# Conditioned residual kernel: one pair of the ring of x loads in three transfers

## The chip, the cores and the metric

The kernel runs on one core of one Trainium2 chip. The metric is the device time of one execution in microseconds (us), less is better. Before the change, three runs gave 353.43, 354.18 and 355.0 us, median 354.18.

## What is computed

x is a float32 array of 128 batches, each 128 channels by 1024 columns. Two layers follow one another, and each adds to x a product with a weight matrix that is looked up per batch:

```python
x = x + einsum('bct,bcd->bdt', x, W0[cond0])              # W0: 200 x 128 x 128
x = x + einsum('bct,bcd->bdt', x, W1[cond1]) + bias[cond1][:, :, None]   # W1: 8 x 128 x 128, bias: 8 x 128
```

Every batch of x (512 KB) is read once and written once, 128 MB in all; the rest is small.

## The kernel before

The kernel multiplies the two layers' matrices first. With J = I + W1 it forms, for each batch, M = W0ᵀ-product with J plus J (lines 226 and 303), and then one product of M with x gives the whole result but for the bias (line 243). TensorE writes it to PSUM in two halves of 512 columns; VectorE adds the bias to the left half (line 311, `left`), ScalarE to the right one (line 335, `right`), and both write over x in the same buffer `xy`, from where the pair is stored.

The host lays x out in 64 pairs of batches, `x[pair, channel, batch, column]`, so that a channel's row of a pair is 8 KB in one piece. The buffer `xy` is a ring of RING = 8 slots, one pair each, 1 MB: 128 partitions (channels) of two batches of 1024 columns. The 64 pairs go through it in ROUNDS = 8 rounds.

Three queues set the order of the work:

- SyncE issues all loads. For each slot it issues the two W0 matrices of the pair LEAD = 2 further on (`load_w0`, line 125, and `load_one`, line 115; a matrix that an earlier batch already brought is skipped by a condition), then waits until the slot's old pair is stored (`stored[s]`, line 158), and issues the pair's load (`load_x`, line 133). One transfer brings 128 rows of 8 KB and adds to `x_loaded[s]`. Only the very last pair is loaded in four pieces (line 170).
- TensorE runs through `results` (line 230) for the first batch of a pair, `product` (line 219) for the next pair, and `results` for the second batch. The wait for `x_loaded[s]` stands before the first batch alone (line 235).
- ScalarE issues the stores (`store`, line 338), one of 1 MB per pair, when both halves of both batches are written. The last pair is stored in four pieces, two of them by SyncE (line 176).

GpSimd picks the matrices of each pair out of their homes (`pick`, line 182). Loads and stores are issued by two different engines and are carried by the core's 16 DMA engines.

Of the kernel before, what the change touches and what calls it, by code (L numbers as in the profile page):

```python
# [11 lines left out]
def conditioned_residual_kernel(nc, x, cond0, cond0_col, cond0_twice, cond1_twice, bias_t, w0_t, w1, out):  # L12
# [11 lines left out]
    NP, C, KP, T = x.shape  # L24
# [5 lines left out]
    RING = 8  # L30
# [5 lines left out]
    HALF = T // 2  # L36
    MB = 2
    YB = 2
    assert PAIRS % RING == 0 and HALF <= 512 and RING % MB == 0 and ROUND_B % YB == 0

    x_v = x.rearrange("n c k t -> n c (k t)")
# [2 lines left out]
    with ExitStack() as ctx:  # L44
        def sb(name, shape, dt=F32):
            return ctx.enter_context(nc.sbuf_tensor(name, shape, dt))

        def sem(name):
            return ctx.enter_context(nc.semaphore(name))


        xy = sb("xy", [C, RING, PAIR, T])
# [19 lines left out]
        home_less_b = sb("home_less_b", [B, 1])  # L72
        y_ps = ctx.enter_context(nc.psum_tensor("y_ps", [D, YB, 2, HALF], F32))
        m_ps = ctx.enter_context(nc.psum_tensor("m_ps", [C, MB, 512], F32))
# [12 lines left out]
        x_loaded = [sem(f"x_loaded{s}") for s in range(RING)]  # L87
        w0_loaded = [sem(f"w0_loaded{s}") for s in range(RING)]
        stored = [sem(f"stored{s}") for s in range(RING)]
        last_x_loaded = [sem(f"last_x_loaded{n}") for n in range(2 * PAIR)]  # L90
        last_stored = sem("last_stored")
        eye_cleared = sem("eye_cleared")
# [6 lines left out]
        y_ready = sem("y_ready")  # L99
        left_out = [sem(f"left_out{s}") for s in range(YB)]  # L100
        right_out = [sem(f"right_out{s}") for s in range(YB)]

        def half(h):
            return slice(h * HALF, (h + 1) * HALF)
# [3 lines left out]
        @block.sync  # L108
        def _(sp):
            def words_of(words):  # L110
                return nc.values_load_multi_w_load_instructions(  # L111
                    words, engines=(mybir.EngineType.SP,),
                    skip_runtime_bounds_check_because="each word is checked against its own range below")[1]

            def load_one(b, s, i, needed):
                sp.dma_start(w0_home[:, bass.ds(b, 1), :].rearrange("k b c -> k (b c)"),  # L116
                             w0_t[bass.ds(nc.s_assert_within(i, 0, N0 - 1), 1), :, :].rearrange("n k c -> (n k) c"),  # L117
                             cond=needed).then_inc(w0_loaded[s], 16)

            def load_w0_first(s):  # L120
                words = words_of(first_words[0:1, s * PAIR:(s + 1) * PAIR])
                for k in range(PAIR):
                    load_one(s * PAIR + k, s, words[k], None)

            def load_w0(r, s):

                sp.wait_ge(w0_loaded[s], r * (PAIR * 16))
                b = r * ROUND_B + s * PAIR
                words = words_of(load_words[0:1, bass.ds(b, PAIR), :].rearrange("o b f -> o (b f)"))
                for k in range(PAIR):  # L130
                    load_one(b + k, s, words[2 * k], nc.s_assert_within(words[2 * k + 1], 0, 1))  # L131

            def load_x(r, s):
                sp.dma_start(xy[:, s, :, :].rearrange("c k t -> c (k t)"),  # L134
                             x_v[bass.ds(r * RING + s, 1), :, :].rearrange("n c f -> (n c) f"))\
                  .then_inc(x_loaded[s], 16)


            sp.dma_start(first_words[:], cond0[:, 0:ROUND_B]).then_inc(first_loaded, 16)
            sp.dma_start(load_words[:].rearrange("o b f -> o (b f)"), cond0_twice).then_inc(cond0_loaded, 16)  # L140
            for s in range(LEAD):
                load_x(0, s)
            sp.wait_ge(first_loaded, 16)
            for s in range(LEAD):
                load_w0_first(s)
            for s in range(LEAD, RING):
                load_w0_first(s)
                load_x(0, s)


            sp.wait_ge(home_ready, 2)
            for s in range(LEAD):
                load_w0(1, s)
            with sp.Fori(1, ROUNDS - 1) as r:
                for s in range(RING):
                    load_w0(*((r, s + LEAD) if s + LEAD < RING else (r + 1, s + LEAD - RING)))

                    sp.wait_ge(stored[s], r * 16)
                    load_x(r, s)

            for s in range(RING - 1):
                if s + LEAD < RING:
                    load_w0(ROUNDS - 1, s + LEAD)
                sp.wait_ge(stored[s], (ROUNDS - 1) * 16)
                load_x(ROUNDS - 1, s)

            sp.wait_ge(stored[LAST], (ROUNDS - 1) * 16)
            for k in range(PAIR):
                for h in range(2):
                    sp.dma_start(xy[:, LAST, k, half(h)], x[NP - 1, :, k, half(h)])\  # L170
                      .then_inc(last_x_loaded[2 * k + h], 16)
            for k in range(PAIR):

                b = LAST * PAIR + k
                sp.wait_ge(left_out[b % YB], (ROUNDS - 1) * (ROUND_B // YB) + b // YB + 1)
                sp.dma_start(out[NP - 1, :, k, half(0)], xy[:, LAST, k, half(0)]).then_inc(last_stored, 16)

            sp.wait_ge(last_stored, 2 * PAIR * 16)
# [38 lines left out]
        @block.tensor  # L217
        def _(pe):
            def product(r, s, first=False):

                pe.wait_ge(picked, r * RING + (s + 1))
                if not first or s >= MB:

                    pe.wait_ge(m_ready[s % MB], r * (RING // MB) + s // MB)
                for k in range(PAIR):
                    last = nc.tensor.matmul(m_ps[:, s % MB, k * D:(k + 1) * D], w0_pick[:, s, k, :],  # L226
                                            j_pick[:, s, k, 0:D], start=True, stop=True)
                last.then_inc(product_ready, 1)

            def results(r, s, k, first=False, last=False):  # L230

                b = s * PAIR + k
                if k == 0:
                    if not last:
                        pe.wait_ge(x_loaded[s], r * 16 + 16)
                    pe.wait_ge(m_ready[s % MB], r * (RING // MB) + (s // MB + 1))
                for h in range(2):
                    if last:
                        pe.wait_ge(last_x_loaded[2 * k + h], 16)
                    if not first or b >= YB:  # L240

                        pe.wait_ge((left_out, right_out)[h][b % YB], r * (ROUND_B // YB) + b // YB)
                    nc.tensor.matmul(y_ps[:, b % YB, h, :], m_sb[:, s, k, :], xy[:, s, k, half(h)],  # L243
                                     start=True, stop=True).then_inc(y_ready, 1)


            pe.wait_ge(eye_ready, 1)
            pe.wait_ge(home_step, 4)
            nc.tensor.matmul(home_ps[0:1, 0:B], home_less_b[:], eye[:], start=True, stop=True)\  # L249
              .then_inc(home_turned, 1)  # L250


            product(0, 0, first=True)
            for s in range(1, RING):
                results(0, s - 1, 0, first=True)
                product(0, s, first=True)
                results(0, s - 1, 1, first=True)
            with pe.Fori(1, ROUNDS) as r:
                results(r - 1, LAST, 0)
                product(r, 0)  # L260
                results(r - 1, LAST, 1)
                for s in range(1, RING):
                    results(r, s - 1, 0)
                    product(r, s)
                    results(r, s - 1, 1)
            for k in range(PAIR):
                results(ROUNDS - 1, LAST, k, last=True)
# [129 lines left out]
```

## Time and profile before

| | before |
|---|---|
| runs, us | 353.43, 354.18, 355.0 (median 354.18) |
| the profiled execution's own time, us | 351.59 |
| its span, first to last instruction, us | 349.8 |
| TensorE / VectorE / ScalarE / GpSimd busy | 79% / 36% / 28% / 20% |
| bytes moved, mean rate | 140.87 MB, 403 GB/s |
| HBM read / written | 76.09 MB / 67.11 MB |

The profile comes from one execution. Of its time, 1.8 us lie outside the span. In the rows further down, a window's line gives its start and end, its length, each engine's busy time with the number of instructions, then the clock granted to TensorE (1.00 is full), the DMA share (the mean busy share of the 16 DMA engines; it can come out a little over 1, since a packet's record overlaps the next one's) and the rate. In the page's second part each digit is a fortieth of the span, in tenths.

### The profile page before, as it was taken

The numbers are of one execution on the slowest core, as the hardware profiler recorded it, in microseconds if no ns is written. First come the engines' busy times: TensorE is split into PE (matmuls) and PEld (weight loads), VectorE is DVE, ScalarE is ACT, GpSimd is POOL, SyncE is SP. The second block draws the span as 40 slices with busy tenths as digits, with TensorE's granted clock in tenths as the row PEclk, the third lists the DMA queues.
The fourth block names the chain that finished last, engine by engine and source line by source line (L and its number), as shares of the span: only waits on it lengthen the run. The fifth ranks groups of instructions, "written<-read, shape, count | busy, mean of one in ns | idle before, by whom it ended". The sixth has DMA issues, their size and how long they took to land.

```text
span 349.8 us, 5415 instructions
## 1 busy us (share of the span) xinstructions
PE 275.1 (79%) x770; PEld 131.7 (38%) x770; DVE 126.6 (36%) x207; ACT 96.9 (28%) x135; POOL 68.9 (20%) x264
## 2 busy tenths in 40 slices
PE   0079999679878879769769769988599589769883
PEld 0044455234333435335324325434255245324441
DVE  1214454324433434334334324443144324333441
ACT  0023335213332313413333312522034213213322
POOL 1053221112212213113112213130222111113100
PEclk9999999989999989998999987999699989989999
DMA  4999999999999999999999999999999999999966
GB/s 180 372 402 406 343 415 412 423 419 419 418 420 425 423 422 418 422 420 418 423 424 422 421 423 423 425 426 420 425 421 424 424 423 426 422 423 416 418 253 248
DMA packets 33886, 140.87 MB, mean 403 GB/s; under 512 B 3924, under 2 KB 16726, under 8 KB 17750
## 3 DMA queue, kind: packets, MB, share of 16 engines
q1 hardware_dynamic: 23044, 73.61, 52.5%
q10 hardware_dynamic: 10834, 67.18, 46.1%
q14 instruction: 7, 0.06, 0.0%
q8 instruction: 1, 0.02, 0.0%
HBM read 76.09 MB, written 67.11 MB: 409 GB/s over the span
## 4 chain that ended last, share of the span: by engine, by line
SPq 43%; DMA 33%; PE 11%; issue 9%; ACT 1%; DVE 1%; ACTq 1%; POOLq 0%; POOL 0%; DVEq 0%
DMA xy<-x 22%; SPq L116 16%; SPq L134 14%; PE y_ps L243 9%; DMA out<-xy 8%; SPq L111 6%; SPq L131 4%; DMA w_sb<-w 3%; SPq L117 3%; PE m_ps L226 2%; ACT xy L335 1%; SPq L170 1%; DVE j_all L296 0%; POOLq L186 0%; ACTq L349 0%
## 5 line engine op out<-in xcount | busy, mean ns | idle before, releaser
L243 PE MATMUL y_ps<-xy,m_sb 128*128 128x512 f32 x512 | 252.7, 627 | 52.5 <-DMA xy<-x 51.6
L243 PEld LDWEIGHTS y_ps<-xy,m_sb 128*128 128x128 f32 x512 | 94.0, 200 | 160.1 <-issue 119.7
L311 DVE TENSOR_SCALAR xy<-y_ps,j_pick 128x512 f32<-128x512 f32 x128 | 96.1, 751 | 153.3 <-PE y_ps L243 153.3
L335 ACT ACTIVATE xy<-y_ps,j_pick 128x512 f32<-128x512 f32 x128 | 87.9, 687 | 224.5 <-PE y_ps L243 222.4
L193 POOL COPY w_pick<-w_home 128x128 f32 x128 | 37.5, 293 | 259.7 <-issue 259.7
L226 PEld LDWEIGHTS m_ps<-j_pick,w_pick 128*128 128x128 f32 x256 | 42.9, 211 | 45.7 <-issue 34.1
L226 PE MATMUL m_ps<-j_pick,w_pick 128*128 128x128 f32 x256 | 43.1, 295 | 10.6 <-POOL j_pick L195 10.6
L303 DVE TENSOR_TENSOR m_sb<-m_ps,j_pick 128x256 f32<-128x256 f32 x64 | 27.2, 424 | 53.2 <-PE m_ps L226 53.2
L195 POOL COPY j_pick<-j_all 128x129 f32 x128 | 37.8, 295 | 0.0
L335 ACT ACT_TABLE_LOAD x7 | 9.0, 1283 | 25.2 <-POOL j_pick L195 19.9
L249 PE MATMUL home_ps<-eye,home_less_b 128*1 128x128 f32 x2 | 0.6, 394 | 7.6 <-DVE home_less_b L280 7.6
L249 PEld LDWEIGHTS home_ps<-eye,home_less_b 128*1 128x1 f32 x2 | 0.1, 80 | 7.6 <-issue 7.6
L296 DVE TENSOR_TENSOR j_all<-w_sb,eye 128x128 f32<-128x128 f32 x8 | 1.7, 285 | 2.5 <-DMA w_sb<-w 2.5
L273 DVE CAST cond_f<-cond_col_sb 128x1 f32<-128x1 int32 x1 | 0.2, 155 | 6.3 <-DMA cond_col_sb<-cond_col 6.3
L291 DVE COPY j_all<-bias_sb 128x8 f32<-128x8 f32 x1 | 0.2, 174 | 3.0 <-DMA bias_sb<-bias_t 3.0
L284 DVE TENSOR_SCALAR pick_words<-home_ps 1x128 int32<-1x128 f32 x1 | 0.3, 280 | 0.8 <-PE home_ps L249 0.8
L201 POOL TENSOR_SCALAR_AFFINE_SELECT eye<-eye 128x128 f32<-128x128 f32 x1 | 0.3, 292 | 0.2 <-POOL eye L199 0.2
L278 DVE TENSOR_TENSOR same_batch<-same,batch_less_b 128x128 f32<-128x128 f32 x1 | 0.3, 291 | 0.0
L275 DVE TENSOR_SCALAR same<-cond_rows,cond_f 128x128 f32<-128x128 int32 x1 | 0.3, 286 | 0.0
L280 DVE TENSOR_REDUCE home_less_b<-same_batch 128x1 f32<-128x128 f32 x1 | 0.3, 286 | 0.0
L287 DVE TENSOR_TENSOR load_words<-home_ps,batch_less_b 1x128 int32<-1x128 f32 x1 | 0.3, 268 | 0.0
L199 POOL MEMSET eye<- 128x128 f32 x1 | 0.2, 204 | 0.3 <-POOLq L376 0.3
(6 smaller groups left out, 0.7 us busy)
## 6 DMA issues: line engine op xcount, KB each, us to landing
xy<-x SPq DMA_DIRECT2D x63, 1024.0 KB, 22.0
out<-xy ACTq DMA_DIRECT2D x63, 1024.0 KB, 9.0
w_home<-w_t SPq DMA_DIRECT2D x128, 64.0 KB
xy<-x SPq DMA_DIRECT2D x4, 256.0 KB, 25.1
w_sb<-w ACTq DMA_DIRECT2D x1, 512.0 KB, 11.7
out<-xy SPq DMA_DIRECT2D x2, 256.0 KB, 3.4
out<-xy ACTq DMA_DIRECT2D x2, 256.0 KB, 3.6
cond_rows<-cond ACTq DMA_DIRECT2D x1, 64.0 KB, 4.0
```

The source lines that it names most:

```text
L111: return nc.values_load_multi_w_load_instructions(words, engines=(mybir.EngineType.SP,), skip_runtime_bounds_check_because="each word is c ...
L116: sp.dma_start(w0_home[:, bass.ds(b, 1), :].rearrange("k b c -> k (b c)"), w0_t[bass.ds(nc.s_assert_within(i, 0, N0 - 1), 1), :, :].rearra ...
L117: w0_t[bass.ds(nc.s_assert_within(i, 0, N0 - 1), 1), :, :].rearrange("n k c -> (n k) c"),
L131: load_one(b + k, s, words[2 * k], nc.s_assert_within(words[2 * k + 1], 0, 1))
L134: sp.dma_start(xy[:, s, :, :].rearrange("c k t -> c (k t)"), x_v[bass.ds(r * RING + s, 1), :, :].rearrange("n c f -> (n c) f"))\
L193: nc.gpsimd.tensor_copy(w0_pick[:, s, k, :], w0_home[:, bass.ds(home, 1), :].rearrange("k b c -> k (b c)"))
L195: last = nc.gpsimd.tensor_copy(j_pick[:, s, k, :], j_all[:, bass.ds(i, 1), :].rearrange("c n d -> c (n d)"))
L226: last = nc.tensor.matmul(m_ps[:, s % MB, k * D:(k + 1) * D], w0_pick[:, s, k, :], j_pick[:, s, k, 0:D], start=True, stop=True)
L243: nc.tensor.matmul(y_ps[:, b % YB, h, :], m_sb[:, s, k, :], xy[:, s, k, half(h)], start=True, stop=True).then_inc(y_ready, 1)
L303: nc.vector.tensor_tensor(m_sb[:, s, :, :], m_ps[:, s % MB, 0:PAIR * D].rearrange("c (k d) -> c k d", k=PAIR), j_pick[:, s, :, 0:D], ALU.a ...
L311: nc.vector.tensor_scalar(xy[:, s, k, half(0)], y_ps[:, b % YB, 0, :], j_pick[:, s, k, D:D + 1], None, ALU.add).then_inc(left_out[b % YB], 1)
L335: nc.scalar.activation(xy[:, s, k, half(1)], y_ps[:, b % YB, 1, :], ACT.Identity, bias=j_pick[:, s, k, D:D + 1]).then_inc(right_out[b % YB ...
```

## The change

In slot 3 of the ring, in all eight rounds, the pair is no longer loaded by one transfer of 128 rows of 8 KB. Three transfers take its place: the first batch with 128 rows of 4 KB, then channels 0 to 119 of the second batch (120 rows of 4 KB), then channels 120 to 127 (8 rows of 4 KB). The last two have semaphores of their own, for which TensorE waits before the second batch. The other seven slots stay as they were, and so does every byte that is moved.

```diff
+    SPLIT = 3
+    MOST = C - C // 16
...
+        most_loaded = sem("most_loaded")
+        rest_loaded = sem("rest_loaded")
...
             def load_x(r, s):
+                if s == SPLIT:
+                    pair = x[bass.ds(r * RING + s, 1), :, :, :]
+                    sp.dma_start(xy[:, s, 0, :], pair[:, :, 0, :].rearrange("n c t -> (n c) t"))\
+                      .then_inc(x_loaded[s], 16)
+                    sp.dma_start(xy[0:MOST, s, 1, :], pair[:, 0:MOST, 1, :].rearrange("n c t -> (n c) t"))\
+                      .then_inc(most_loaded, 16)
+                    sp.dma_start(xy[MOST:C, s, 1, :], pair[:, MOST:C, 1, :].rearrange("n c t -> (n c) t"))\
+                      .then_inc(rest_loaded, 16)
+                    return
                 sp.dma_start(xy[:, s, :, :].rearrange("c k t -> c (k t)"),
...
+                if k == 1 and s == SPLIT:
+                    pe.wait_ge(most_loaded, r * 16 + 16)
+                    pe.wait_ge(rest_loaded, r * 16 + 16)
```

On SyncE's queue, inside the loop over the rounds, the place between the W0 loads of pair 5 and those of pair 6 reads before (a DMA row gives target, source, rows and elements of a row; `stored3` is the semaphore of slot 3's store):

```order
L116 DMA w_home<-w_t 128x128
L134 ISA [waits stored3]
L134 DMA xy<-x 128x2048
L111 ISA [waits w0_loaded6]
L111 TENSOR_LOAD load_words
```

and with the change:

```order
L120 DMA w_home<-w_t 128x128
L140 ISA [waits stored3]
L140 DMA xy<-x 128x1024
L142 ISA
L142 DMA xy<-x 120x1024
L144 ISA
L144 DMA xy<-x 8x1024
L115 ISA [waits w0_loaded6]
L115 TENSOR_LOAD load_words
```

One transfer has become three, all behind the same wait, and the W0 loads of pair 6 stand behind all three.

On TensorE's queue, in round 0, the two batches of pair 3 with the product of pair 4 between them read before:

```order
L243 MATMUL y_ps<-xy,m_sb 128x512 [waits left_out0,m_ready1,x_loaded3]
L243 MATMUL y_ps<-xy,m_sb 128x512 [waits right_out0]
L226 MATMUL m_ps<-j_pick,w_pick 128x128 [waits m_ready0,picked]
L226 MATMUL m_ps<-j_pick,w_pick 128x128
L243 MATMUL y_ps<-xy,m_sb 128x512 [waits left_out1]
```

and with the change:

```order
L259 MATMUL y_ps<-xy,m_sb 128x512 [waits left_out0,m_ready1,x_loaded3]
L259 MATMUL y_ps<-xy,m_sb 128x512 [waits right_out0]
L239 MATMUL m_ps<-j_pick,w_pick 128x128 [waits m_ready0,picked]
L239 MATMUL m_ps<-j_pick,w_pick 128x128
L259 MATMUL y_ps<-xy,m_sb 128x512 [waits left_out1,rest_loaded,most_loaded]
```

`x_loaded3` now stands for the first batch alone, and the second batch's first matmul carries two waits more. The order of the matmuls is the same.

## Rows read from the trace of the kernel before

**Rows 1.** The page: span, engines, and the DMA line by slices.

```profile
span 349.8 us, 5415 instructions
...
PE 275.1 (79%) x770; PEld 131.7 (38%) x770; DVE 126.6 (36%) x207; ACT 96.9 (28%) x135; POOL 68.9 (20%) x264
...
DMA  4999999999999999999999999999999999999966
```

**Rows 2.** Windows of the middle, 40 us each.

```profile
core 0: us, PE busy (x) PEld busy (x) DVE busy (x) ACT busy (x) POOL busy (x), PEclk, DMA share, GB/s
40.00:80.00 40.00, 34.52 (x104) 17.22 (x103) 16.16 (x25) 12.65 (x18) 6.47 (x25) 0.96 1.02 415
160.00:200.00 40.00, 33.17 (x98) 15.35 (x97) 16.15 (x25) 12.81 (x18) 8.49 (x32) 1.00 1.02 421
280.00:320.00 40.00, 33.31 (x88) 15.98 (x89) 14.10 (x22) 9.62 (x14) 7.19 (x28) 0.91 1.02 423
```

**Rows 3.** TensorE's waits: total us, times, longest.

```profile
PE y_ps L243 <- DMA xy<-x: 51.6, 31, 3.9
PE m_ps L226 <- POOL j_pick L195: 10.6, 1, 10.6
PE home_ps L249 <- DVE home_less_b L280: 7.6, 1, 7.6
```

**Rows 4.** Line 134, the load of a pair: from issue to landing.

```profile
L134 SPq DMA_DIRECT2D xy<-x x63: 339/424/4049, 1.5 to 311.6; - x63
...
DMA to landing us min/median/max: 6.7/22.0/29.7
```

**Rows 5.** Windows of the tail, columns as in rows 2.

```profile
334.50:337.50 3.00, 2.04 (x5) 0.68 (x4) 0.79 (x2) 0.69 (x1) 0.00 (x0) 1.00 0.31 130
336.00:336.50 0.50, 0.00 (x0) 0.00 (x0) 0.00 (x0) 0.45 (x1) 0.00 (x0) 1.00 0.20 82
340.00:342.50 2.50, 2.50 (x6) 0.76 (x4) 1.49 (x2) 0.69 (x1) 0.00 (x0) 1.00 0.11 43
341.00:341.50 0.50, 0.50 (x2) 0.19 (x1) 0.00 (x0) 0.50 (x1) 0.00 (x0) 1.00 0.06 25
```

**Rows 6.** The end of the chain of waits: start, length, what.

```profile
317.96 25.84 DMA xy<-x
343.80 0.04 issue
343.84 2.00 PE y_ps L243 x4
345.84 0.02 issue
345.86 0.69 ACT xy L335
```

**Rows 7.** TensorE's timeline in the tail, in brackets the idle time before.

```profile
331.58 1.98 PE L243 MATMUL y_ps<-xy,m_sb 128*128 128x512 f32 x4 [1.45 <-DMA xy<-x]
...
336.69 1.96 PE L243 MATMUL y_ps<-xy,m_sb 128*128 128x512 f32 x4 [0.96 <-DMA xy<-x]
...
343.84 1.98 PE L243 MATMUL y_ps<-xy,m_sb 128*128 128x512 f32 x4 [1.32 <-DMA xy<-x]
```

**Rows 8.** The page: packets in all, and the two queues (loads q1, stores q10).

```profile
DMA packets 33886, 140.87 MB, mean 403 GB/s; under 512 B 3924, under 2 KB 16726, under 8 KB 17750
...
q1 hardware_dynamic: 23044, 73.61, 52.5%
q10 hardware_dynamic: 10834, 67.18, 46.1%
```

**Rows 9.** SyncE's queue around 170 us: start and length of issues.

```profile
168.81 0.34 SPq L134 DMA_DIRECT2D xy<-x  x1
171.33 1.66 SPq L116 DMA_DIRECT2D w_home<-w_t  x2
173.19 2.94 SPq L134 DMA_DIRECT2D xy<-x  x1
```

## The prediction, made before the result was known

> **What bounds the kernel now.** I read the page first, then the tail in windows, the chain of waits, and the issues of the two queues.
>
> The span is 349.8 us and TensorE is busy for 79% of it, VectorE for 36%, ScalarE for 28% [rows 1]. None of them is full. The DMA line of the page stands at 9 from the second slice on, and the windows of the middle show a DMA share of 1.02 in each of three stretches of 40 us, at 415 to 423 GB/s [rows 1, 2]. (A share a little over 1 is what sixteen engines give when each starts a packet as the one before it ends.) So the kernel moves bytes as fast as its DMA engines take them. The waits say the same: TensorE stood 51.6 us for loads of x, in 31 waits, and for hardly anything else after the start [rows 3]. A load of a pair lands 22.0 us (median) after its issue while it needs a few when the queue is short (the shortest took 6.7 us) [rows 4]: it stands in a queue that is never empty.
>
> The tail shows something that the averages hide. Between 340 and 342.5 us the DMA share is 0.11, and in the half microsecond from 341.0 it is 0.06, which is one engine of sixteen (1/16 = 0.0625). From 334.5 to 337.5 us it is 0.31, and at 336.0 it is 0.20, about three engines of sixteen [rows 5]. Yet the last load of x, issued at 317.96, lands only at 343.80, and the chain that ended last is that load, then 2.00 us of matmuls and a ScalarE pass of 0.69 us [rows 6]. TensorE waits three times there, each time for x, until 331.58, 336.69 and 343.84 [rows 7]. All engines got the same number of rows, so **one DMA engine is slower than the rest** and has fallen behind over the whole run; two others are behind by less. A load is only done when its slowest engine is done. The fast engines could work ahead in their queue until nothing was left, and then stood idle. How far: in the 2.5 us at 0.11 one engine is full (1.02 of 1.76), so each of the other fifteen is idle for about 2.4 us. In the 3.0 us at 0.31 three are full (3.06 of 4.96), so each of the other thirteen is idle for about 2.6 us. Those thirteen thus have 5.0 us to spare and the next two slowest 2.4 us. Which engine is the slow one no view shows.
>
> **The change, part by part.** The price of a packet comes from the two queues: 23044 packets and 73.61 MB took 52.5% of sixteen engines' span, that is 0.525 x 16 x 349.8 = 2938 us, and 10834 packets and 67.18 MB took 46.1%, 2580 us [rows 8]. Two equations of the form packets x a + MB x b give a = 10 ns for a packet and b = 36.8 us per MB. A row of 8 KB costs 311 ns by this and one of 4 KB 161 ns (an estimate: no row of 4 KB is in this trace). The page gives 17750 packets under 8 KB of 33886, so the rest, 16136 or about 126 loads and stores of 128 rows, are one packet per row of 8 KB [rows 8].
>
> 1. Slot 3, first batch: 128 rows of 4 KB. The slot's rows of 8 KB become two of 4 KB. Each engine has 8 rows of 8 KB per load; they become 16 packets, 8 more x 10 ns x 8 rounds = 0.64 us on each engine. Two more completions per round on each engine, at most 2 x 10 ns x 8 = 0.16 us. Sum **0.8 us** on each engine.
>
> 2. Slot 3, second batch: 120 rows, then 8. I take it that a transfer is dealt in equal shares of whole rows, to as many of the sixteen engines as divide its rows. For 128 rows that is 8 to each. 120 is not a multiple of 16 but of 15, so 15 engines get 8 rows and one gets none; the last 8 rows go one each to eight engines. Eight engines thus carry a ninth row: 8 rounds x 161 ns = 1.3 us, **2.1 us** with the 0.8. Seven keep their 8 rows: 0.8 us. **One engine is relieved** of 8 rows in each of 8 rounds: 64 x 161 ns = 10.3 us less, some 9.6 us in all. That is far more than the 5.0 us by which the slowest is behind. The trace of before has only transfers of 128 rows of this size, so it does not show the dealing. [...] The order listing of the change confirms only the shapes.
>
> 3. SyncE's queue: two more DMA issues per round, behind the same wait for the stored slot. A free issue takes 0.34 us and those that take up to 2.94 us are held by a full queue [rows 9]. 2 x 0.34 x 8 = 5.4 us of SyncE's time. I put it at nothing: the load it delays is queued 22.0 us ahead [rows 4]. Were that cover gone, 0.7 us per round would come through, 5.4 us in all. Behind them in the queue stand the W0 loads of pair 6, as far ahead.
>
> 4. TensorE: the first batch of pair 3 may start once its own half is in; the second waits for two semaphores in place of none. TensorE has already issued the product of pair 4 when it comes to that wait, so nothing that others need is queued behind it; the wait ends no later than the whole load ended before. I put gain and cost at nothing, since in the ring DMA sets the pace, and slot 3 is four pairs before the end.
>
> So the sum depends on who was slow. If it is the relieved engine, the end moves to the next slowest. They had 2.4 us of idle time in the tail and get 0.8 to 2.1 us more work: a gain of 0.3 to 1.6 us if they alone set the end. The thirteen others had 5.0 us and pay 0.8: a gain of 4.2 us if the two catch up. I take the middle of 0.3 and 4.2, **2.2 us**, because the timed runs lie 2.6 us above the profiled one (354.18 against 351.59) and the arrears may be larger there. From the profiled execution's 351.6 that gives 349.4, and from the median 354.2 it gives **352.0 us**.
>
> [...] First the row: with 64 KB loads of W0 mixed in all through the ring, the DMA share stays at 1.02 [rows 2]; no gap opens between small transfers. [...]
>
> **The rivals.**
>
> *A, forecast: the slowest engine is the one that the 120 rows skip.* For it: one engine stands out, and one gets relief. [...] Chance 0.55; gain 0.3 to 4.2, so 350.0 to 353.9, likeliest 352.0.
>
> *B, the slowest is one of the seven that keep their rows.* It gets 0.8 us more: 355.0. Chance 0.12.
>
> *C, slower: the slowest is one of the eight with a ninth row.* It has no idle time to absorb anything [rows 5], so the whole 2.1 us reach the end: 356.3. It decides from the point where an engine with a ninth row is less than 2.1 us behind the slowest in arrears; the next two are 2.4 us away from it, so even in A it is near. For it: eight engines of sixteen are of this kind, and there are three laggards to fall among them. Chance 0.21.
>
> *D, the 15 engines get in each other's way.* Engines that hold other rows than usual may write into the same part of the memory. At worst a row of 4 KB takes twice 161 ns: 64 x 161 ns = 10.3 us, all against A's gain; with a third of it, 3.4 us, the time is 355.4. Nothing in the trace of before speaks for or against it. Chance 0.07. [...]
>
> *E, the dealing stays even* (7.5 rows on average, nobody skipped): only 0.8 us, 355.0. Chance 0.05.
>
> **How the numbers follow.** A measurement of this kernel can tell about 0.5%, 1.8 us, from no change. A gives more than that in three cases of four: 0.40 faster, 0.13 within, 0.02 slower. B 0.10 within, 0.02 slower. C, with 2.1 us just over the bound, 0.05 within and 0.16 slower. D 0.01, 0.02, 0.04. E 0.04 and 0.01. Sum: 0.41 faster, 0.34 within, 0.25 slower. The range runs from 348.9, which is A's upper gain of 4.2 with part of the 2.6 us by which the timed runs may lag more, to 356.9, C with a little of D. Below it I leave 0.05, above it 0.12. A's own range is 348.9 to 353.9.
>
> **What would show it.** The page after has 8 x 128 more packets and about as many bytes. Right: the stretches of the tail with a share of 0.06 are gone or shorter, the last load of x lands 2 us or more earlier and the time from issue to landing of the last loads falls. C or B: the same lone engine, its stretch longer by 1 to 2 us. D: a lower GB/s at a share of 1.02 all through the ring. The 120-row load itself should land no later than the 8-row one. A share under 1 in the middle would refute the whole reading.

## The result, and the profile after

The change made the kernel slower. Four runs of it gave a median of 364.73 us (362.42 to 365.62) against 353.81 us (353.13 to 355.0) of before: a ratio of 1.0332, with a 95% interval of 1.0292 to 1.0372, so 3.3% by the ratio; the medians lie 10.9 us apart, 3.1%. Ratios with an interval, here and below, leave out runs that lie over 1.5% above the fastest of their kernel, while medians are of all runs. The forecast was 352.0 us in a range of 348.9 to 356.9.

The page of the profiled execution after, its parts 1 to 3 (columns as in [rows 1] and [rows 8]):

```profile
span 362.5 us, 5463 instructions
...
PE 277.2 (76%) x770; PEld 131.8 (36%) x770; DVE 126.7 (35%) x207; ACT 97.0 (27%) x135; POOL 68.9 (19%) x264
...
DMA  4999999999999999999999999999999999999966
...
DMA packets 35094, 140.87 MB, mean 389 GB/s; under 512 B 4108, under 2 KB 16910, under 8 KB 19982
...
q1 hardware_dynamic: 24252, 73.61, 53.6%
q10 hardware_dynamic: 10834, 67.18, 44.9%
```

The compute engines do the same work as before, within 2.1 us on TensorE. The DMA engines are again busy from the second slice to the tail, they move the same 140.87 MB, and they take longer over it. The sum of both queues is (0.536 + 0.449) x 16 x 362.5 = 5713 us of engine time, where [rows 8] gave 2938 + 2580 = 5518 us: 195 us more, or 12.2 us on each of the sixteen. The span grew by 12.7 us. Packets alone don't explain it: 1208 more at the 10 ns of the prediction are 12 us in all, 0.8 us on each engine. What is left, some 183 us, is rows that take longer. (The last digit of a share is worth about 6 us in such a sum, and three profiles with almost the same DMA work, of before and of the two tries at its tail below, differ by 30 us: 5507 to 5537.) The stores' queue, whose packets are the same ones as before, grew by only 24 us; the loads' queue grew by 171 us.

The short packets tell how many engines took part. There are 184 more under 512 B (4108 against the 3924 of [rows 8]), 23 per round. If each engine that carries a transfer ends its share with one short packet, slot 3 had 16 of them per round before and has 16 + 15 + 8 = 39 now, which is 23 more. Sixteen in all three transfers would give 32 more. (The first try at the tail below has two transfers of 128 rows fewer than before and 32 short packets fewer, 3892.) So the 120 rows went to fifteen engines and the 8 rows to eight, as the prediction took it. Which fifteen, the counts don't say.

The same stands in the windows. From 80 to 280 us, before:

```profile
80.00:280.00 200.00, 164.12 (x461) 77.43 (x459) 74.35 (x116) 59.63 (x83) 41.32 (x156) 0.95 1.02 422
```

and after (columns as in [rows 2]):

```profile
80.00:280.00 200.00, 160.51 (x436) 75.92 (x435) 70.11 (x109) 56.59 (x78) 39.30 (x148) 0.92 1.02 404
```

The DMA share is 1.02 in both, and the rate fell from 422 to 404 GB/s, by 4.3%. The engines are no less busy; a byte takes longer on the average. That is what the prediction had named as the mark of its rival D.

The tail after, windows, and the end of the chain of waits:

```profile
344.00:345.00 1.00, 0.15 (x1) 0.15 (x2) 0.00 (x0) 0.25 (x1) 0.00 (x0) 1.00 0.42 174
349.00:350.00 1.00, 0.01 (x1) 0.04 (x1) 0.00 (x0) 0.69 (x1) 0.00 (x0) 1.00 0.05 20
353.00:355.00 2.00, 2.00 (x6) 0.95 (x5) 0.75 (x1) 0.69 (x1) 0.00 (x0) 1.00 0.09 36
```

```profile
333.74 23.36 DMA xy<-x
357.09 0.04 issue
357.14 1.14 PE y_ps L259 x2
```

The lone engine of [rows 5] is still there, at 349 us and nearly so from 353 to 355 us. In [rows 6] the last load landed at 343.80 us; here at 357.09. TensorE still waits most for x, 61.9 us in place of the 51.6 of [rows 3]:

```profile
PE y_ps L259 <- DMA xy<-x: 61.9, 33, 4.6
```

The two larger parts of slot 3's load, as the page's last part has them (count, size, median us to landing), were as far ahead as other loads, so SyncE's extra issues were covered (that the long issues of [rows 9] are held by a full queue is my reading; those rows show only that an issue took 0.34 us and another 2.94):

```profile
xy<-x SPq DMA_DIRECT2D x55, 1024.0 KB, 22.2
...
xy<-x SPq DMA_DIRECT2D x8, 512.0 KB, 23.2
xy<-x SPq DMA_DIRECT2D x8, 480.0 KB, 25.0
```

### The profile page after: what moved, and what is told of

Read it like the earlier page. It is cut to its first block, busy times and chain, and to the rows that moved or that the text cites. A ratio compares the mean times of both kernels' runs of the same rounds, so it can differ in the third digit from the quotient of the medians.

```text
span 362.5 us, 5463 instructions
## 1 busy us (share of the span) xinstructions
PE 277.2 (76%) x770; PEld 131.8 (36%) x770; DVE 126.7 (35%) x207; ACT 97.0 (27%) x135; POOL 68.9 (19%) x264
## 2 busy tenths in 40 slices
DMA packets 35094, 140.87 MB, mean 389 GB/s; under 512 B 4108, under 2 KB 16910, under 8 KB 19982
## 3 DMA queue, kind: packets, MB, share of 16 engines
q1 hardware_dynamic: 24252, 73.61, 53.6%
## 4 chain that ended last, share of the span: by engine, by line
SPq 50%; DMA 31%; issue 10%; PE 5%; ACT 1%; DVE 1%; ACTq 1%; POOLq 0%; POOL 0%; DVEq 0%
DMA xy<-x 21%; SPq L120 16%; SPq L147 11%; DMA out<-xy 7%; SPq L115 7%; PE y_ps L259 4%; SPq L144 4%; SPq L135 4%; SPq L121 4%; DMA w_sb<-w 3%; SPq L142 2%; SPq L183 1%; SPq L140 1%; PE m_ps L239 1%; ACT xy L351 1%
## 5 line engine op out<-in xcount | busy, mean ns | idle before, releaser
L259 PE MATMUL y_ps<-xy,m_sb 128*128 128x512 f32 x512 | 254.8, 632 | 63.0 <-DMA xy<-x 61.9
L351 ACT ACT_TABLE_LOAD x7 | 9.0, 1283 | 25.1 <-POOL j_pick L208 19.8
## 6 DMA issues: line engine op xcount, KB each, us to landing
xy<-x SPq DMA_DIRECT2D x4, 256.0 KB, 22.8
```

The lines of the kernel that those rows point to most:

```text
L351: nc.scalar.activation(xy[:, s, k, half(1)], y_ps[:, b % YB, 1, :], ACT.Identity, bias=j_pick[:, s, k, D:D + 1]).then_inc(right_out[b % YB ...
```

## Experiments on the split itself

Three theories stood against each other: **crossing** (an engine writes into the same part of the memory as another one, and rows slow down), **unevenness** (the ninth row and the empty engine), and **small rows and more transfers**. How crossing has the rows dealt to the engines is a supposition of mine: no view shows which engine writes which channel.

**Two transfers of 128 rows.** The change with nothing split by channels:

```diff
-                    sp.dma_start(xy[0:MOST, s, 1, :], pair[:, 0:MOST, 1, :].rearrange("n c t -> (n c) t"))\
-                      .then_inc(most_loaded, 16)
-                    sp.dma_start(xy[MOST:C, s, 1, :], pair[:, MOST:C, 1, :].rearrange("n c t -> (n c) t"))\
-                      .then_inc(rest_loaded, 16)
+                    sp.dma_start(xy[:, s, 1, :], pair[:, :, 1, :].rearrange("n c t -> (n c) t"))\
+                      .then_inc(most_loaded, 16)
```

> Slot 3 is loaded by two transfers of 128 rows of 4 KB, one per batch; nothing is split by channels. Three theories for the 10.9 us that the change added. P, crossing: a transfer of fewer than 128 channels is dealt to the engines in blocks of neighbouring channels, so that engines write where other engines write, and rows take up to twice as long; here no such transfer is left, so P expects before + 0.8 us for the smaller rows, within 0.5% of before. U, unevenness: the ninth row on eight engines and the empty sixteenth; here each has 8 rows, so also about +0.8. S, small rows and more transfers: most of the 10.9 us stays, at least +7.

Measured: 353.18 us against 351.75, a ratio of 1.0031 (0.9997 to 1.0066). The window and the queues:

```profile
80.00:280.00 200.00, 165.90 (x459) 80.73 (x459) 73.26 (x115) 59.11 (x82) 40.00 (x151) 0.92 1.02 422
```

```profile
q1 hardware_dynamic: 24196, 73.61, 52.9%
q10 hardware_dynamic: 10834, 67.18, 45.9%
```

The rate is back at 422 GB/s, with almost as many packets as the change has (24196 on the loads' queue against 24252). The queues sum to (0.529 + 0.459) x 16 x 350.5 = 5541 us, 22 us over before or 1.4 us on each engine (a tenth of a per cent in the shares is 0.35 us of this). Small rows cost no more than about what the prediction's 0.8 us said, and most of the 10.9 us comes from the split by channels.

**112 channels and 16; 64 and 64.** Both give every engine the same number of rows, if all sixteen share each transfer; their pages show 256 more packets under 512 B than before (4180), which is 32 per round, so they do:

```diff
-    MOST = C - C // 16
+    MOST = C - C // 8
```

> As the change, but 112 channels and then 16. Both numbers divide by 16, so each engine gets 7 rows and 1 row and the load is as even as before. U expects the cost to go: +0.8 to +1 us. P expects it to stay, since the blocks of neighbours still cross: +8 to +14 us, with the rate in the middle of the run at 390 to 410 GB/s at a DMA share of 1.02. S expects the same as the change, +11.

```diff
-    MOST = C - C // 16
+    MOST = C // 2
```

> As the change, but 64 channels and then 64: 4 rows for each engine in either transfer, even again. U: +1 us. S: +11 as the change. P: each transfer writes only half of the memory's channels with all sixteen engines, two of them on each part at all times, where 120 rows did so in part; so at least as much as the change, +11 to +20 us.

Measured: 359.84 us for 112 and 16, a ratio of 1.0223 (1.0192 to 1.0253); 363.01 us for 64 and 64, a ratio of 1.0330 (1.0288 to 1.0372), both against 351.75. So an even dealing costs 8 and 11 us by the medians. Unevenness can't be the bulk of the change's 10.9 us. It may be a part: the change was not run again beside these two, and the four runs of before beside it (353.13 to 355.0) lie high among the thirteen here (351.47 to 355.88), so a difference of 2 or 3 us between the change and 112 and 16 is not resolved. The windows of 112 and 16, then of 64 and 64:

```profile
80.00:280.00 200.00, 161.23 (x447) 75.72 (x445) 72.03 (x112) 57.27 (x79) 39.70 (x149) 0.95 1.02 410
```

```profile
80.00:280.00 200.00, 160.78 (x443) 76.80 (x442) 70.58 (x111) 57.27 (x79) 39.47 (x148) 0.93 1.02 410
```

410 GB/s in both at a full DMA share, between the 422 and the 404. The whole expectation for 64 and 64 was met at its lower end: twice the crowding that I had reckoned with at 64 channels did not show as more time than 120 and 8 took.

**Two slots split.** `SPLIT = (3, 6)`, with semaphores for each slot.

> The change made in slots 3 and 6 in place of slot 3 alone. If the cost comes per transfer (P or S), twice the dose gives about twice the cost, +18 to +24 us. U, by arrears of the slowest engine alone, gives +4 us (2 x 2.1). If the cost of one slot was a single disturbance of the ring's order that a second one does not repeat, it stays near +11.

Measured: 374.87, 375.55, 380.91 and 384.06 us against 351.75. The two lower ones, which the rule of the first section leaves in, lie 23.5 us over it. The window shows 395 GB/s:

```profile
80.00:280.00 200.00, 159.32 (x427) 75.80 (x426) 68.20 (x106) 53.71 (x76) 38.23 (x144) 0.90 1.02 395
```

Twice the dose costs a little over twice the 10.9 us. The cost comes with every such transfer and is no single disturbance.

**The small transfer alone.** Slot 3 by two transfers of 128 rows, and one extra load of the last 8 channels in each round:

```diff
+                    if not isinstance(r, int) or r:
+                        sp.wait_ge(probed, r * 16)
+                    sp.dma_start(probe_sb[MOST:C, :], x[0, MOST:C, 1, :]).then_inc(probed, 16)
```

> Slot 3 by two transfers of 128 rows, as in the first run of this study, and behind them one extra load of 8 rows of 4 KB per round at channels 120 to 127, into a buffer that nobody reads. It adds the change's small transfer and the ninth row without the 120-row transfer. If the 120 rows cross, the small one adds only its own row and some crowding, +1.3 to +4 us over the run with two transfers, and at least 6 of the change's 10.9 us belong to the 120 rows. [...]

Measured: 354.71 us against 351.81, a ratio of 1.0071 (1.0042 to 1.0100). The kernel without the extra load stood at 1.0031, so the small transfer and its ninth row cost about 1.4 us (0.0040 x 352), near the 1.3 us of a ninth row. The two intervals together leave some 1.6 us either way, so it isn't clear of nothing either. The rate stays up:

```profile
80.00:280.00 200.00, 164.23 (x452) 78.69 (x451) 72.42 (x113) 58.25 (x81) 39.31 (x148) 0.91 1.02 421
```

This run has three transfers for slot 3 in each round, as the change has, so the number of transfers isn't the cause either. Most of the 10.9 us belong to the 120 rows.

## Experiments on the place of a write

The direct test of crossing leaves the kernel before as it is and adds loads that nobody reads. All read the same rows of x; only the channels that they write differ. Two loads of 8 rows of 8 KB per round write channels 0, 4, ... 28 in the first run and channels 64, 68, ... 92 in the second. In both, 128 more packets than before are under 512 B (4052 against 3924), 8 for each load, which fits 8 rows dealt one each to eight engines. Two loads are then 2 x 8 x 311 ns = 5.0 us of work on each of those eight, and four are 10.0 us, an estimate from the prediction's price of a row. "Owners" in the expectations are the engines that the crossing theory supposes for a channel in transfers of 128 rows. No view shows an engine's channels, nor that the same eight engines carry the loads wherever these write.

```diff
+    PROBE = 3
+    AT = slice(0, 32, 4)
...
+                if s == PROBE:
+                    if not isinstance(r, int) or r:
+                        sp.wait_ge(probed, r * 32)
+                    for i in range(2):
+                        sp.dma_start(probe_sb[AT, i, :], x_v[i, 0:8, :]).then_inc(probed, 16)
```

> The kernel before with two extra loads of 8 rows of 8 KB after slot 3's load in each round, into a buffer that nobody reads, at channels 0, 4, 8, ... 28. [...] Expected: no slowed rows, +5 us if the slowest engine is among the eight, +0 to +2.6 us if it is among the other eight (those are up to 2.4 to 5 us ahead in the tail). Unevenness as the cause of the change's 10.9 us would want more than +11 here, since this is twice and more of the ninth rows' load.

> [...] Only the place of the write differs from the run at channels 0 to 28. Crossing: both the extra rows and the owners' rows are slowed, each by up to its own length, so 2 to 6 us more than at channels 0 to 28. Unevenness or the number of transfers: the same time as there.

Measured: 359.02 us (1.0134, 1.0067 to 1.0200) at channels 0, 4, ... 28, and 360.57 us (1.0202, 1.0135 to 1.0268) at channels 64, 68, ... 92, both against 352.09. The intervals overlap: by itself inconclusive. From 80 to 280 us the rate was 419 and 412 GB/s at a share of 1.02. So the dose was doubled (`for i in range(4)`), and a third place was added.

> The kernel before with four extra loads of 8 rows of 8 KB after slot 3's load in each round, at channels 0, 4, ... 28: twice the dose of the run with two at the same channels. Work on eight engines: 4 x 8 x 311 ns = 10.0 us. Crossing: rows go to their engine's own part, so the cost is this work at most, +8 to +10 us.

> The same four loads at channels 64, 68, ... 92. Same engines, rows and bytes. Crossing: +3 to +8 us over the run at channels 0 to 28, and 10 to 20 GB/s less in the middle of the run at a DMA share of 1.02. If the place of the write does not matter: the same time as there within 1%.

> The same four loads at eight neighbouring channels, 0 to 7. [...] Crossing: the longest of the three, +12 to +40 us. [...]

| four extra loads of 8 rows per round, at channels | median us | ratio to before (351.81) |
|---|---|---|
| 0, 4, ... 28 | 363.75 | 1.0313 (1.0240 to 1.0387) |
| 64, 68, ... 92 | 372.44 | 1.0569 (1.0498 to 1.0640) |
| 0 to 7 | 378.17 (371.54 to 380.27) | no interval |

The first two are clear of noise. The same rows, bytes and number of transfers cost 11.0 us at one set of channels and 20.0 at the other (by the ratios), and the intervals don't meet. **The time of a load depends on which channels it writes.** Loads of 128 rows write channels 64 to 92 too, and the kernel before moves 422 GB/s with them, so those channels are not slow in themselves; that it is the pairing of engine and channel is the likeliest reading, but no view shows which engine wrote what.

The packed loads, at channels 0 to 7, are not set apart from those at 64 to 92. Their four runs spread from 371.54 to 380.27 us, and the lowest, 19.7 us above before and the only one within 1.5% of the fastest, lies among those of 64 to 92 (368.63 to 374.25). That is within the 12 to 40 us that I gave; no run shows the price of a row that its upper end stands on, and that they would be the longest of the three is not shown.

Three more parts of the expectations did not hold. The difference of 9.0 us is a little over the 3 to 8 expected. The rate in the middle hardly differs between the first two, 413 and 410 GB/s. And the first place was to have no slowed rows, yet its rate is below the 422 of before at a full share:

```profile
80.00:280.00 200.00, 161.76 (x446) 76.97 (x445) 71.23 (x111) 57.26 (x79) 39.30 (x148) 0.93 1.02 413
```

```profile
80.00:280.00 200.00, 164.32 (x441) 78.71 (x440) 70.08 (x109) 54.88 (x77) 39.29 (x148) 0.89 1.01 410
```

The loads' queues say the same, first place, then second:

```profile
q1 hardware_dynamic: 23556, 75.71, 53.5%
q1 hardware_dynamic: 23556, 75.71, 53.4%
```

With spans of 362.5 and 366.9 us these are 3103 and 3135 us of engine time, 165 and 197 us over the 2938 of before. The 256 extra rows at 311 ns are 80 us of it. So even at channels 0, 4, ... 28 some 80 us are slowed rows, where crossing as I had it allows none, and the 11.0 us there are not only the 10.0 us of work on eight engines.

The two places that the runs tell apart, at 363.75 and 372.44 us, stand in the order that crossing gives. The runs don't show which engines carried the extra loads, and they don't show that the 120 rows lose their time in this way: fifteen engines also share out the reading of x in another way than sixteen, and no run separates the reading side from the writing side there.

## Experiments on the slowest engine

The forecast rested on the slowest engine being the one that gets relief. To find it, the two extra loads per round were cut to fewer rows: n rows at channels 0, 4, ... give 5.0 us of work (2 x 8 x 311 ns) to the n lowest engines, if rows are dealt one to an engine from the lowest number, which is my assumption. The edit for seven rows, and likewise for the others:

```diff
-    AT = slice(0, 32, 4)
+    AT = slice(0, 28, 4)
...
-                        sp.dma_start(probe_sb[AT, i, :], x_v[i, 0:8, :]).then_inc(probed, 16)
+                        sp.dma_start(probe_sb[AT, i, :], x_v[i, 0:7, :]).then_inc(probed, 16)
```

> The run with two extra loads of 8 rows at channels 0, 4, ... 28 again, with more rounds, as the base of the next two: +4 to +7 us. It has 5.0 us of work more on the first eight engines, if rows are dealt one each from the lowest number.

> The same with 7 rows, at channels 0, 4, ... 24: engine 7 (counted from 0) gets nothing more, engines 0 to 6 get 5.0 us as before. If engine 7 is the slowest, its arrears hide 2.4 us or more of this and the cost falls to +0 to +2.6 us. If the slowest is among engines 0 to 6, the cost stays as with 8 rows. If it is among 8 to 15, both are +2.6 at most.

> The same with 4 rows, at channels 0, 4, 8, 12: only engines 0 to 3 get 5.0 us more. If the slowest is one of them, +4 to +7 us; if not, 0 to +2.6 us.

> The run with two extra loads per round, now of 6 rows, at channels 0, 4, ... 20: engines 0 to 5 get 5.0 us more. Eight and seven rows cost 1.2 to 1.4%, four rows nothing, so the slowest engine should be 4, 5 or 6. If it is 6, the cost now falls to 0 to +2.6 us; if it is 4 or 5, it stays at +4 to +7 us.

> The same with 5 rows, at channels 0, 4, ... 16: engines 0 to 4. +4 to +7 us only if the slowest is engine 4; 0 to +2.6 us if it is 5 or 6.

Eight, seven and four rows ran on one chip, six and five on another.

| rows of the extra loads | median us | ratio to before (352.29; last two rows 351.40) |
|---|---|---|
| 8 | 357.07 | 1.0115 (1.0074 to 1.0155) |
| 7 | 357.86 | 1.0143 (1.0100 to 1.0187) |
| 4 | 352.95 | 1.0010 (0.9980 to 1.0040) |
| 6 | 357.18 | 1.0152 (1.0102 to 1.0203) |
| 5 | 359.05 | 1.0188 (1.0137 to 1.0239) |

Four rows cost nothing that can be told, five cost 6.6 us (4.8 to 8.4). The short packets bear out one row per engine: 80 more than before under 512 B with five rows (4004), 64 with four (3988), which is 2 x 8 x 5 and 2 x 8 x 4. Which engines these are, the counts don't say. By the dealing that the experiment assumes, the first chip's slowest engine is then among numbers 4 to 6 (counted from 0) and the second chip's among 0 to 4; it is number 4 only if it is the same one on both. Were the slowest an engine above 7, five to eight rows should cost 2.6 us at most, and they cost 4.1 to 6.6. By the same dealing it is not engine 7 (counted from 0) either: seven rows, which leave that one out, cost 5.0 us and eight rows 4.1.

Another reading stays open, and the windows rather speak for it: that loads which write channel 16 are dear, whoever carries them. From 80 to 280 us, with 4, 5, 6, 7 and 8 rows:

```profile
80.00:280.00 200.00, 167.32 (x460) 80.59 (x461) 73.84 (x115) 58.63 (x81) 40.37 (x152) 0.91 1.02 422
80.00:280.00 200.00, 161.91 (x457) 76.84 (x456) 73.03 (x114) 58.64 (x81) 40.68 (x152) 0.95 1.02 416
80.00:280.00 200.00, 164.53 (x459) 78.22 (x458) 73.44 (x115) 58.66 (x81) 39.75 (x150) 0.93 1.02 417
80.00:280.00 200.00, 166.23 (x459) 78.03 (x458) 73.28 (x115) 58.65 (x81) 41.93 (x157) 0.94 1.02 419
80.00:280.00 200.00, 164.06 (x447) 78.81 (x445) 72.03 (x112) 57.95 (x80) 39.62 (x148) 0.91 1.02 416
```

With four rows the rate is that of before; from five on it is 1% lower at the same share, the mark of slowed rows. A late engine alone would leave the others idle and lower the share, as it does in the tail (0.06 at 341.0 us in [rows 5]). The step is small, though: the earlier run with eight rows at the same channels had 419. Four rows at channels that include 16 would have told the two apart and were not run.

The tails don't decide it either. A stretch with one busy engine is there with five rows and with eight:

```profile
341.00:343.00 2.00, 1.01 (x3) 0.30 (x2) 0.47 (x1) 0.69 (x1) 0.00 (x0) 1.00 0.11 45
346.00:348.00 2.00, 1.50 (x4) 0.38 (x2) 1.03 (x2) 0.69 (x1) 0.00 (x0) 1.00 0.06 25
```

```profile
342.00:343.00 1.00, 1.00 (x4) 0.40 (x3) 0.68 (x1) 0.15 (x1) 0.00 (x0) 1.00 0.05 20
```

and with seven rows it lasts about 1 us (0.08 and 0.06 in the two halves from 343.50 us, 0.04 and 0.08 in those from 347.50), within 2 us that average 0.37 and 0.36:

```profile
343.00:345.00 2.00, 2.00 (x8) 1.04 (x7) 0.84 (x2) 0.72 (x2) 0.00 (x0) 1.00 0.37 152
347.00:349.00 2.00, 2.00 (x6) 0.82 (x5) 0.75 (x1) 0.84 (x2) 0.00 (x0) 1.00 0.36 150
```

## Two tries at the tail of the kernel before

The last pair is loaded in four pieces with rows of 2 KB. Two versions loaded it in fewer: two pieces of 4 KB rows (the edit below), and one of 8 KB rows.

```diff
-                for h in range(2):
-                    sp.dma_start(xy[:, LAST, k, half(h)], x[NP - 1, :, k, half(h)])\
-                      .then_inc(last_x_loaded[2 * k + h], 16)
+                sp.dma_start(xy[:, LAST, k, :], x[NP - 1, :, k, :]).then_inc(last_x_loaded[k], 16)
```

> The kernel before with the last pair loaded by two transfers of 128 rows of 4 KB in place of four with rows of 2 KB. In the tail the slowest engine has its last loads in one queue and stores of 8 KB rows in the other. If an engine takes turns between the two queues packet by packet, 32 packets of 2 KB wait for up to 32 packets of 8 KB, and 16 packets of 4 KB for only 16. Expected then: the last load of x lands 2 to 4 us earlier, and the time falls by 1 to 3 us. If the order is set otherwise (by bytes or by arrival), within 0.5%, or 0.5 us longer for the later start of the first half.

> The same with one transfer of 128 rows of 8 KB for the last pair. By turns of packets: 8 packets wait for 8; the load lands 4 us or more earlier than before on the slow engine, but all four matmuls of each batch now start together after it. Net -2 to -4 us by turns; +1 to +2 us if turns don't matter, since the first batch waits for the second one's rows.

Measured: 352.98 us (0.9999, 0.9972 to 1.0025) and 352.55 us (0.9993, 0.9966 to 1.0020), against 352.09. No gain. Whether the loads landed sooner after their issue can't be told: with two pieces the profile has 22.5 us (median of the two), where the four pieces took 25.1 on the page of before, but 22.8 on that of the change and 17.8 to 24.6 on those of the other runs.

```profile
DMA to landing us min/median/max: 22.0/22.5/22.9
```

TensorE, which in [rows 7] stood still twice after 334 us, has no gap in the profile of the two pieces between 328.40 and its end at 346.76, later than the 345.84 of [rows 6]. It had waited 3.26 us at 328.40 for the pair before:

```profile
328.40 3.75 PE L241 MATMUL y_ps<-xy,m_sb 128*128 128x512 f32 x4 [3.26 <-DMA xy<-x]
331.95 1.06 PE L224 MATMUL m_ps<-j_pick,w_pick 128*128 128x128 f32 x4
...
341.44 5.32 PE L241 MATMUL y_ps<-xy,m_sb 128*128 128x512 f32 x12
```

This execution had something else, too. Four matmuls took 3.75 us at 328.40 where [rows 7] has 1.98, because the clock granted to TensorE fell during that wait, to a mean of 0.76 from 327.00 to 328.40 us and 0.50 from there to 332.20 (columns as in [rows 2]):

```profile
328.00:333.00 5.00, 4.60 (x9) 2.56 (x10) 0.75 (x1) 0.69 (x1) 1.06 (x4) 0.50 0.68 283
```

So a part of the late end is the clock and not the order of the loads. The profile of the version with one piece has the full clock and shows the row of matmuls by itself: no gap from 334.75 to the end at 346.23.

```profile
334.75 1.98 PE L241 MATMUL y_ps<-xy,m_sb 128*128 128x512 f32 x4 [1.97 <-DMA xy<-x]
...
340.90 5.33 PE L241 MATMUL y_ps<-xy,m_sb 128*128 128x512 f32 x12
```

In both, the end is set by a row of matmuls that begins when the pair before has landed, and no longer by the last load. Neither version is better than the kernel before, and no other run of the study is.

## Why the prediction was wrong

**What bounds the kernel: right.** DMA sets the pace; every run that changed a DMA cost showed it in the rate at a full share or in the tail, and the extra issues on SyncE and the extra waits on TensorE cost nothing that could be found (two transfers in place of one, 1.0031).

**Point 1, small rows, 0.8 us: right.** The first experiment measured 0.3%, about 1.1 us, with an interval from nothing to 2.3 us.

**Point 2, the dealing: right in number.** The short packets after the change fit fifteen engines for the 120 rows and eight for the 8. That rules out rival E, sixteen engines for each.

**Point 2, the ninth row, 1.3 us: not contradicted, minor in weight.** The small transfer alone cost about 1.4 us, give or take 1.6.

**Point 2, relief and rival A: no relief was seen.** The gain of 2.2 us stood on the guess that the slowest engine is the one left out. After the change a lone late engine is still in the tail, and the experiment with 4 to 8 rows speaks for one of the first eight, if rows are dealt from the lowest number and as far as slowed rows don't explain it. The trace of before showed one slow engine but not which, and I gave 0.55 to the one engine that would gain. No run shows which engine the 120 rows skip, and with sixteen engines and three laggards nothing in the rows favoured that one: that it is the slowest was a guess. If the slowest is one of the first eight, this part alone is the prediction's own rival C, 2.1 us: the right sign, a fifth of the size.

**The step that failed: the price of a row.** The sum took every row of 4 KB at 161 ns, in whatever transfer it comes, and left the rest to rival D, at a chance of 0.07 and with 3.4 us. Measured are 10.9 us, and with two transfers of 128 rows, where the rows have the same size, 1.4 by the medians. D's mark, a lower rate at a share of 1.02, came as described. I called "a third of it" without a row to support it, when the trace of before could not exclude the whole. Against the kernel with two transfers of 128 rows the change spends 5713 - 5541 = 172 us more of engine time; over the 960 rows of the eight transfers of 120 that is 179 ns for each, so such a row takes about twice its 161 ns. The 17 us by which this lies over D's bound (154.6 us for 960 rows) are less than the 30 us by which unchanged work differs between profiles, so whether the owners' rows beside them slow down too is open. Open as well is D's mechanism, engines that meet on one part of the memory, which was my supposition: the extra loads at two places show that the channels matter, not that this is what the 120 rows suffer.

**The even case.** Rival E put an even dealing at 0.8 us more. Where the counts of packets fit one, with 112 and 16 channels and with 64 and 64, the split cost 8.1 and 11.3 us. Every split by channels here lost.

**Small slips in the working.** A's range is given once as 350.0 to 353.9 and once as 348.9 to 353.9; the sum of its gains gives the first. The full 10.3 us of D, 362.3 us by the prediction's way of reckoning, lay outside the stated range although nothing in the rows spoke against it.

## What to carry to other kernels

When DMA is full, load all 128 channels in each transfer. Loaded by fewer channels at a time, the same bytes took longer here: 4 MB of the 141, loaded in two parts of their channels, cost 2 to 3%. A lower rate at an unchanged DMA share is the mark. Stores were not tried. Before a change is built on relieving the slowest engine, find out which it is: a few extra rows on n engines narrow it down, as far as it is known which engines get them, and if the same n rows are also written to other channels, since the place of a write has a price of its own.

## What the runs showed of the hardware

- 32 extra transfers of 8 rows of 8 KB cost 11.0 us at channels 0, 4, ... 28 and 20.0 at 64, 68, ... 92; nothing but the channels written differs.
- Slot 3's second batch, 0.5 MB in each of eight rounds, cost 8.1 us more in 112 and 16 channels and 11.3 in 64 and 64 (by the medians); the slot in two transfers of 128 rows cost 1.4.
- At a DMA share of 1.02 the rate can be 422 or 395 GB/s for the same bytes. The share doesn't tell whether the engines work well.
- Packets under 512 B grow by one for each engine that a transfer is dealt to, as the counts fit: 23 per round for 120 and 8 rows in place of one transfer of 128, 32 for 112 and 16, 5 for a transfer of five rows.
- Near the end of most profiles there is a stretch with about one of sixteen DMA engines busy. With extra loads of n rows, four cost nothing measurable and five 6.6 us; whether that is a slow engine or a dear channel is open.
